# Graph network kernel on one core: gathered window codes, joint one-hot tiles, rotating PSUM banks, y by two blocks

**Trace summary.** The page is one execution under the profiler, slowest core; times in us unless marked ns, Lnnn a source line. Parts: engine busy times, 40 slices in busy tenths (PEclk is TensorE's granted clock), DMA queues, the critical chain, the costliest instruction groups (busy, mean ns, idle before and its releaser), DMA issues.

```text
span 374.2 us, 8301 instructions
## 1 busy us (share of the span) xinstructions
PE 319.7 (85%) x3034; PEld 255.9 (68%) x3034; DVE 228.6 (61%) x616; ACT 149.7 (40%) x327; POOL 36.7 (10%) x85
## 2 busy tenths in 40 slices
PE   0968998889889889888988986896999999999950
PEld 0537887879889889888988985454555656666640
DVE  2639230699879888999888643323444442455583
ACT  1124333356655753665466465531222221111411
POOL 6400401010110110011001000111110100000001
PEclk9999999999889889999988988998999999999985
DMA  5450112041242251344224200000000000000012
GB/s 106 112 153 25 42 59 70 2 142 56 87 142 58 86 140 60 100 130 136 64 86 142 73 2 0 0 2 0 2 0 1 2 1 2 0 0 2 0 42 50
DMA packets 24563, 20.35 MB, mean 54 GB/s; under 512 B 9488, under 2 KB 23601, under 8 KB 24524
## 3 DMA queue, kind: packets, MB, share of 16 engines
q1 hardware_dynamic: 18674, 14.99, 14.1%
q0 software_dynamic: 1856, 3.80, 3.6%
q10 hardware_dynamic: 3994, 1.03, 1.3%
HBM read 18.78 MB, written 1.01 MB: 53 GB/s over the span
## 4 chain that ended last, share of the span: by engine, by line
PE 68%; DVE 15%; ACT 9%; issue 3%; DMA 3%; POOL 0%; DVEq 0%; SPq 0%; ACTq 0%; PEldq 0%
PE PS L1252 16%; PE PS L1261 12%; PE PS L1222 11%; PE PS L1336 9%; PE PS L1377 5%; PE PS L1381 4%; ACT big L1042 3%; PE PS L1242 3%; ACT X L1021 2%; PE PS L1392 2%; DVE rdeg L716 2%; DMA big<-in_dst,big 2%; DVE work L782 1%; PE PS L1366 1%; PE PS L1233 1%
## 5 line engine op out<-in xcount | busy, mean ns | idle before, releaser
L1042 ACT ACTIVATE big<-PS 128x500 f16<-128x500 f32 (+2 forms) x163 | 83.6, 571 | 67.5 <-PE PS L1222 67.0
L716 DVE TENSOR_TENSOR rdeg<-work,rdeg 128x1008 bf16<-128x1008 bf16 (+1 forms) x127 | 81.9, 684 | 20.8 <-PE PS L1222 11.8
L1336 PE MATMUL PS<-big,work 125*128 125x500 f16 (+1 forms) x350 | 69.2, 350 | 0.0
L1252 PE MATMUL PS<-work 128*64 128x25 f32 x1000 | 66.7, 223 | 0.0
L1252 PEld LDWEIGHTS PS<-work 128*64 128x64 f32 x1000 | 64.1, 145 | 3.2 <-issue 0.9
L1336 PEld LDWEIGHTS PS<-big,work 125*128 125x128 f16 x350 | 31.9, 96 | 32.0 <-issue 0.3
L1222 PE MATMUL PS<-rdeg 128*128 128x125 bf16 x401 | 38.8, 250 | 15.3 <-ACT big L1042 10.8
L1261 PE MATMUL PS<-work,big 125*125 125x129 f16 x625 | 51.1, 251 | 0.0
L1261 PEld LDWEIGHTS PS<-work,big 125*125 125x125 f16 x625 | 49.6, 168 | 0.0
L1222 PEld LDWEIGHTS PS<-rdeg 128*128 128x128 bf16 x401 | 29.5, 113 | 21.2 <-ACT big L1042 8.4
L835 DVE TENSOR_TENSOR work<-work,PS 125x256 f32<-125x256 f32 (+1 forms) x14 | 5.5, 392 | 52.2 <-ACT work L1126 52.1
(11 more groups left out here) (204 smaller groups left out, 310.3 us busy)
## 6 DMA issues: line engine op xcount, KB each, us to landing
work<-in_edge_attr SPq DMA_DIRECT2D x101, 128.0 KB, 2.3
work<-in_edge_attr POOLq DMA_DIRECT2D x24, 128.0 KB, 2.9
X<-in_x ACTq DMA_DIRECT2D x1, 781.2 KB
out<-work SPq DMA_DIRECT2D x1, 500.0 KB
out<-work SPq DMA_DIRECT2D x1, 250.0 KB
big<-in_dst SPq DMA_DIRECT2D x1, 207.5 KB
big<-in_src SPq DMA_DIRECT2D x1, 207.5 KB
key_scratch<-big SPq DMA_DIRECT2D x1, 207.5 KB
```

The costliest lines, as they stand in the source:

```text
L716: v.tensor_tensor(two[:, 0:m, 0:KW].rearrange("p g (k t) -> p g k t", t=2), codes[:, bass.ds(it * SG + first, m), :].unsqueeze(2).to_broad ...
L1042: act.activation(a3_unit(it, u, n), bank(UBANK[u % 5], n * P).rearrange("p (g s d) -> p s g d", g=n, d=GD), ACT.Copy).then_inc(unit_free, 1)
L1252: ins = mm(PS[H:128, 5, s * SD:(s + 1) * SD], ering[:, s, c, :], one_e[:, s, c, :], start=(c == 0), stop=(c == SC - 1))
L1336: ins = mm(bank(S % 2, w), parts[S // NT][0:P, s, :], a3_tile(t, s)[0:P], start=(s == 0), stop=(s == NB - 1))
```

**Timings so far.**

| what | value |
|---|---|
| median of 3 runs | 375.33 us |
| the profiled execution, its own time | 375.83 us |
| its span in the trace | 374.2 us |
| PE busy | 319.7 us (85%) |
| DVE (VectorE) busy | 228.6 us (61%) |
| ACT (ScalarE) busy | 149.7 us (40%) |
| 0 to 19 us: PE / DVE / ACT busy | 9.43 / 8.56 / 2.72 us |
| 100 to 150 us: PE / DVE / ACT busy | 46.53 / 43.10 / 28.43 us |
| 255 to 360 us: PE / DVE / ACT busy | 99.94 / 49.09 / 22.14 us |
| chain that ended last: PE / DVE / ACT | 68% / 15% / 9% |

**Reference program.**

```python
# N = 3125 nodes, H = 64, E = 53125 edges sorted by dst (every node has an edge to itself)
h = x @ W.T
x = layernorm(x + segment_sum(h[src], dst) / max(cnt, 1))
h = x
for t in range(2):
    a = concat([h[dst], h[src], e], axis=1) @ W_msg[t] + b_msg[t]
    act = segment_sum(a, dst) / max(deg, 1)
    h = gru_cell(act, h, W_ih[t], W_hh[t], b_ih[t], b_hh[t])
out = layernorm(x + h)
```

**Patch.**

- The windows of src and dst are gathered for all 625 groups, and the codes of the last 500 are made from them like those of the first 125; the key, its DRAM copy and the integer operations on it are gone.
- The window starts of the first 125 groups are looked for ahead of those of the rest; x is loaded in two halves, behind the first gather.
- A batch's low and high one-hot tiles stand side by side in one buffer and are written by one VectorE operation.
- The five PSUM banks of the units go round over step boundaries (unit number modulo 5), where before each step began at the first bank; a unit waits for the one five before it.
- Two blocks of x are transposed at once, and y is made for two blocks at once with a block-diagonal weight.
- Edge features, y tiles and first-layer blocks are placed otherwise between the batches; the first batch no longer waits for the second round's weights.
- The layer norm's mean and variance come from one `bn_stats` over two interleaved blocks (each half's count, mean and sum of squares) instead of a `bn_stats` and a `bn_aggr` per block; the square root is scaled by 1/64.

```diff
+            sp.wait_ge(kwin0_in, 2 * 16)
+            sp.dma_start(X0[0:P, 0:XHALF, :], x.rearrange("(b p) f -> p b f", p=P)[:, 0:XHALF, :]).then_inc(x_in[0], 16)
             sp.wait_ge(estart_ready, 1)
-            sp.wait_ge(kwin0_in, 2 * 16)
             load_windows(0, 0, SS_SP, False)
-            sp.wait_ge(key_ready, 1)
-            sp.dma_start(key_dram.rearrange("(p c) -> p c", c=EC), key[0:P, :]).then_inc(key_out, 16)
...
+            def gather(into, whole, j, landed):
+                pool.indirect_dma_start(out=into, out_offset=None, in_=whole.rearrange("(n o) -> n o", o=1),
+                                        in_offset=bass.IndirectOffsetOnAxis(ap=ptr_i[0:P, j:j + 1], axis=0)
+                                        ).then_inc(landed, 16)
+            gather(sw_i[0:P, 0, :], src, 0, kwin0_in)
+            gather(dw_i[0:P, 0, :], dst, 0, kwin0_in)
             pool.wait_ge(ptrs_ready, 2)
-            pool.indirect_dma_start(out=ewin_i[0:P, :], out_offset=None, in_=dst.rearrange("(n o) -> n o", o=1),
-                                    in_offset=bass.IndirectOffsetOnAxis(ap=ptr_i[0:P, 5:6], axis=0)
-                                    ).then_inc(ewin_in, 16)
+            gather(ewin_i[0:P, :], dst, 5, ewin_in)
+            for j in range(1, 5):
+                pool.wait_ge(ptrs_ready, 3 if j < 3 else 4)
+                gather(sw_i[0:P, j, :], src, j, kwin_in)
+                gather(dw_i[0:P, j, :], dst, j, kwin_in)
...
-            pool.wait_ge(key_out, 16)
-            key_rows = key_dram.rearrange("(n o) -> n o", o=1)
-            for j in range(1, 5):
-                pool.wait_ge(ptrs_ready, 3)
-                pool.indirect_dma_start(out=kwin[0:P, j, :], out_offset=None, in_=key_rows,
-                                        in_offset=bass.IndirectOffsetOnAxis(ap=ptr_i[0:P, j:j + 1], axis=0)
-                                        ).then_inc(kwin_in, 16)
...
+            passed(slice(0, P))
+            picks(slice(0, P))
+            passed(slice(P, 6 * P))
...
+            picks(slice(P, 6 * P))
             count(1)
             pointers(5, 6)
-            for n in range(2, 6):
-                count(n)
-            pointers(1, 5)
+            count(2)
+            count(3)
+            pointers(1, 3)
...
+            def low_codes(j):
+                ch.done(v.tensor_scalar(hw[0:P, j, :], sw_i[0:P, j, :], 1.0 / P, -(P - 1) / 2.0 / P, ALU.mult, ALU.add))
+                ch.done(v.tensor_scalar(hw[0:P, j, :], hw[0:P, j, :], MAGIC, -MAGIC, ALU.add, ALU.add))
+                ch.done(v.scalar_tensor_tensor(lo_w[0:P, j, :], hw[0:P, j, :], -float(P), sw_i[0:P, j, :],
+                                               ALU.mult, ALU.add))
+                dve.sem_inc(wcodes_ready, 1)
+            def fifths(j):
+                ch.done(v.tensor_scalar(qw[0:P, j, :], dw_i[0:P, j, :], 0.2, -0.4, ALU.mult, ALU.add))
+                ch.done(v.tensor_scalar(qw[0:P, j, :], qw[0:P, j, :], MAGIC, -MAGIC, ALU.add, ALU.add))
+                ch.done(v.scalar_tensor_tensor(hw[0:P, j, :], hw[0:P, j, :], float(GD), dw_i[0:P, j, :],
+                                               ALU.mult, ALU.add))
+            def high_codes(j, n):
+                ch.done(v.scalar_tensor_tensor(hw[0:P, j, :], qw[0:P, j, :], float(NB * GD - GD), hw[0:P, j, :],
+                                               ALU.mult, ALU.add))
+                ch.done(v.tensor_tensor(hi_w[0:P, j, :], hw[0:P, j, :],
+                                        gcol[0:P, j].unsqueeze(2).to_broadcast([P, n, WIN]), ALU.subtract))
+                dve.sem_inc(wcodes_ready, 1)
+            dve.wait_ge(consts, 26)
             dve.wait_ge(kwin0_in, 2 * 16)
-            ch.done(v.tensor_scalar(hw[0:P, :], sw_i[0:P, :], 1.0 / P, -(P - 1) / 2.0 / P, ALU.mult, ALU.add))
-            ch.done(v.tensor_scalar(hw[0:P, :], hw[0:P, :], MAGIC, -MAGIC, ALU.add, ALU.add))
-            ch.done(v.scalar_tensor_tensor(lo_w[0:P, :], hw[0:P, :], -float(P), sw_i[0:P, :], ALU.mult, ALU.add))
-            dve.sem_inc(wcodes_ready, 1)
-            ch.done(v.tensor_scalar(qw[0:P, :], dw_i[0:P, :], 0.2, -0.4, ALU.mult, ALU.add))
-            ch.done(v.tensor_scalar(qw[0:P, :], qw[0:P, :], MAGIC, -MAGIC, ALU.add, ALU.add))
-            ch.done(v.scalar_tensor_tensor(hw[0:P, :], hw[0:P, :], float(GD), dw_i[0:P, :], ALU.mult, ALU.add))
-            ch.done(v.scalar_tensor_tensor(hw[0:P, :], qw[0:P, :], float(NB * GD - GD), hw[0:P, :], ALU.mult, ALU.add))
-            ch.done(v.tensor_scalar(hi_w[0:P, :], hw[0:P, :], gcol[0:P, 0:1], None, ALU.subtract))
-            dve.sem_inc(wcodes_ready, 1)
+            low_codes(slice(0, 1))
+            fifths(slice(0, 1))
+            high_codes(slice(0, 1), 1)
+            count(4)
+            count(5)
+            pointers(3, 5)
...
+            def pair_stats(y, b):
+                if b + 1 < NB:
+                    two = y[0:P, b:b + 2, :].rearrange("p b f -> p f b")
+                else:
+                    two = y[0:P, b, :].unsqueeze(2).to_broadcast([P, H, 2])
+                return v.bn_stats(mv[0:P, b:b + 2, :].rearrange("p b s -> p (b s)"), two)
...
-                ch.done(v.tensor_scalar(gsum[0:P, 0:n, :], S[:, :, H:2 * H], 1.0 / LO, None, ALU.mult))
-                ch.add(v.reciprocal(rnode[0:P, sl], rnode[0:P, sl]))
-                v.tensor_tensor(gsum[0:P, 0:n, :], gsum[0:P, 0:n, :], S[:, :, 0:H], ALU.add).then_inc(gcn_done, 1)
+                ch.wait()
+                ch.done(v.reciprocal(rnode[0:P, sl], rnode[0:P, sl]))
+                v.tensor_tensor(gsum[0:P, 0:n, :], S[:, :, 0:2 * H], rnode[0:P, sl].unsqueeze(2).to_broadcast([P, n, 2 * H]),
+                                ALU.mult).then_inc(gcn_done, 1)
                 dve.wait_ge(gcn_done, i + 1)
-                ch.wait()
-                for k in range(n):
-                    b = 2 * i + k
-                    ch.add(v.scalar_tensor_tensor(X0[0:P, b, :], gsum[0:P, k, :], rnode[0:P, b:b + 1], X0[0:P, b, :],
-                                                  ALU.mult, ALU.add))
-                ch.wait()
-                for k in range(n):
-                    ch.add(v.bn_stats(gst[0:P, k, :], X0[0:P, 2 * i + k, :]))
-                ch.wait()
-                for k in range(n):
-                    ch.add(v.bn_aggr(mv[0:P, 2 * i + k, :], gst[0:P, k, :]))
-                ch.wait()
+                ch.done(v.tensor_tensor(X0[0:P, sl, :], X0[0:P, sl, :], gsum[0:P, 0:n, 0:H], ALU.add))
+                ch.done(v.scalar_tensor_tensor(X0[0:P, sl, :], gsum[0:P, 0:n, H:2 * H], 1.0 / LO, X0[0:P, sl, :],
+                                               ALU.mult, ALU.add))
+                ch.done(pair_stats(X0, 2 * i))
                 dve.sem_inc(gvar_ready, 1)
...
+                if (0, 3) <= at <= (1, 3):
+                    y_rest(6 * it + i - 3)
                 if at == (0, 5):
-                    y_rest(2)
-                    y_rest(3)
+                    dve.wait_ge(kwin_in, 8 * 16)
+                    low_codes(slice(1, 5))
                 if at == (1, 0):
-                    y_rest(4)
+                    fifths(slice(1, 5))
                 if at == (1, 1):
-                    y_rest(5)
-                    y_rest(6)
-                if at == (1, 5):
-                    dve.wait_ge(win_t, 3)
-                    low_codes(slice(P, NG), bank(4, 4 * P))
-                if at == (2, 0):
-                    high_codes(slice(P, NG))
+                    high_codes(slice(1, 5), 4)
...
-                if it >= 2 and i == 1:
+                if it >= 2 and i == 0:
                     gcn_take(it - 2)
-                if it >= 2 and i == 5:
+                if it >= 2 and i == 4:
                     gcn_scale(it - 2)
...
-                for two, codes in ((one_lo[i % 3], lo2), (one_hi[i % 3], hi2)):
-                    v.tensor_tensor(
-                        two[:, 0:m, 0:KW].rearrange("p g (k t) -> p g k t", t=2),
-                        codes[:, bass.ds(it * SG + first, m), :].unsqueeze(2).to_broadcast([128, m, KW // 2, 2]),
-                        iota_k[:, 0:KW].rearrange("p (k t) -> p k t", t=2).unsqueeze(1).to_broadcast([128, m, KW // 2, 2]),
-                        ALU.is_equal).then_inc(one_ready, 1)
-            def one_es(it, ns):
+                v.tensor_tensor(
+                    one[i % 3][:, 0:2 * m, 0:KW].rearrange("p g (k t) -> p g k t", t=2),
+                    codes[:, it * SG + first:it * SG + first + m, :, :].rearrange("p g c t -> p (g c) t").unsqueeze(2
+                        ).to_broadcast([128, 2 * m, KW // 2, 2]),
+                    iota_k[:, 0:KW].rearrange("p (k t) -> p k t", t=2).unsqueeze(1).to_broadcast([128, 2 * m, KW // 2, 2]),
+                    ALU.is_equal).then_inc(one_ready, 1)
...
-                    if i == 2:
-                        one_es(it, ns)
+                    if i == 1:
+                        one_es(it, 0)
+                    if i == 3 and ns > 5:
```

(184 more changed lines are left out.)

143 lines of the change are left out of this document (52 added, 91 removed).

**Predicted.** The prediction took TensorE to bound the build loop, with VectorE coming close after the change. Its terms gave 375 - 20 (loop) - 8 (ahead) - 4 (step 0) - 4 (steps 1 to 2) - 1 (behind) = 338 us, range 327 to 352.

**Outcome.** The kernel now needs 9.1% less time.

| | before | after |
|---|---|---|
| median, four runs each | 375.37 us | 341.37 us |
| ratio, 95% interval | | 0.9094, 0.9042 to 0.9145 |
| span of the profiled execution | 374.2 us | 340.1 us |

The account below looks back on a forecast made before the run.

Parts of the forecast that it names:

- The loop, 20 us for eleven steps: Build loop: without most of TensorE's 1.8 us hold and up to 1.5 us slow pace, steps fall from 13.8 to 11.9 us.
- The banks as what removes the hold: End of each build step: PSUM banks that go round, with spread copies, remove most of TensorE's 1.8 us hold.
- the units' copies spread: End of each build step: ScalarE's unit copies spread out, named beside the banks for removing most of the 1.8 us hold.
- VectorE as the next limit, 11.5 to 12 us a step: Build loop: TensorE alone would want about 10.5 us a step, VectorE an estimated 11.5 to 12 us.
- Ahead of the loop, 8 us: Before the build loop: gather 2 us, shorter first search 1 us, overlap with the weights' matmuls 5 us.
- the first batch goes at 32.11: Before the loop: first batch said to wait for the second round's weight copies and VectorE's one-hots behind; 5 us to gain.
- The 3 us of the search and the gather: Before the loop: gather no longer sharing queues with x saves 2 us, a shorter first search 1 us.
- The overlap of 5 us: Before the loop: second-round weight copies and VectorE's one-hots overlap with the weights' matmuls, saving 5 us.
- Step 0 and the passage to step 2, 4 and 4 us: Step 0: pairing y and half the transposes gone, 4 us; between steps 1 and 2: shorter wait for key codes, 4 us.
- pairing y saves little: Step 0: y costs 2.00 us a tile; pairing saves little, but with half the transposes gone 4 us.
- Behind the loop, 1 us: After the build loop: rounds bound by TensorE stay as they are; at most 1 us from the last norm.
- My rival: Build loop: many short VectorE waits keep TensorE slow, step about 17 us, time near 400 us; chance of slower 0.05.

**Why the prediction was right, and where it was not.**

The change took the kernel from 375.37 to 341.37 us (ratio 0.9094); I had said 338, 327 to 352. The main cause is TensorE's pace: in the build loop and in step 0 the kernel before ran for long stretches at 1.2 GHz, and the change lets it run at 2.4 GHz. TensorE is busy 297.2 us instead of 319.7 with nearly the same matmuls, 22.5 of the 34.1 us that the span lost; the rest is time in which it waited. The number came near partly by luck: the term ahead of the loop was 5.5 us too large, and those for steps 0 and 1 and for the part behind the loop were 3 us too small. The terms, one by one:

- **The loop, 20 us for eleven steps: 19.4 us for the ten steps 2 to 11; the mechanism right, the sizes off against each other.** It was read as a hold of TensorE at each step's end, where it waits for free PSUM banks, with a slow stretch behind it. Both were there. But the hold leaves TensorE idle for 0.43 and 0.65 us, 1.1 us a step and not 1.8, as four matmuls run between the two waits. And the slow stretch follows it only in six of steps 3 to 11 in the kernel before (13.7 to 13.8 us each); in the other three the hold stands too and the clock does not fall (12.4 us each). So a fall costs 1.3 us, about 8 of the 16 us that steps 3 to 11 gained. Without hold and falls a step takes TensorE 11.2 us, where I had estimated 10.5. I had put every step at 13.8 us before and 11.9 after; steps 3 to 11 average 13.3 and 11.5.
- **The banks as what removes the hold: only half right.** Put alone into the kernel before, banks that go round bring 12 us (361.54 beside 373.34 us). In the changed kernel, going back to fixed banks costs nothing (342.03 us), and going back to TensorE's old order besides costs little if anything (343.08 us; steps 3 to 11 are 1.6 us longer). With these two undone, putting ScalarE's two normalizing operations (0.65 us) back between the last unit copies of a step brings the hold, the falls of the clock and the step of 13.7 us back: 362.85 us. So the change removed the hold twice over, by the banks and by where ScalarE normalizes. I had named "the units' copies spread" in passing and given the banks the credit. The earlier normalization was not put alone into the kernel before.
- **VectorE as the next limit, 11.5 to 12 us a step: right for three of the ten steps.** The three that carry the input checks take 11.9 to 12.1 us and are VectorE's; five take 11.2 us and are TensorE's, and two lie between. The joint one-hot operation takes 1.205 us (1.23 estimated). With two operations again the kernel took 346.2 us, 4.8 more: steps 3 to 11 lost 3.9 us, and step 0 lost 5.5, as TensorE's clock fell in it behind 1.55 us of idle time. The Trainium skill, "VectorE: DVE Perf Modes", in the section on the TRN2 errata, says that an operation from SBUF pays a fixed extra latency, so that many small ones pay it each time. The trace agrees, with 0.15 us saved by each join of two. Of the 16 us that steps 3 to 11 gained (119.74 to 103.76), banks alone brought 9.6 (110.11), with VectorE then busy 18.89 of 20 us; the other 6.4 came with the rest of the change.
- **Ahead of the loop, 8 us: wrong, 2.5 us at the first batch and 0.6 us at the second.** The step that failed is "the first batch goes at 32.11". That batch was the second; the first stood at 29.87 us. The 3 us of the search and the gather were there: VectorE starts on the gathered windows at 15.65 us, before at 19.27, and its first one-hots are ready at about 23.7 us, before at 29.8. The overlap of 5 us was not: TensorE has its two rounds of weight matmuls ahead of the first batch in its own order, and these now bind. The second of them started at 22.29 us and starts at 21.98, and the first batch follows at 27.35. The second batch still waits for the second round's weights in a roundabout way: the edge windows are transposed only when these are copied (28.41 us), and VectorE turns them into codes (29.55, 0.69 us) ahead of the second batch's one-hots (30.27, 1.22 us).
- **Step 0 and the passage to step 2, 4 and 4 us: the sum near, the parts wrong.** Step 0 gained 12.3 us and step 1 lost 2.4. I wrote that pairing y saves little "as the columns stay". They stay, and at the same low clock a y tile goes only from 2.00 to 1.82 us; but TensorE was at 1.2 GHz through the whole of step 0 though it was busy 29.6 of 30 us (the same edge matmul takes 0.11 us there and 0.066 after), and with pairs it is at 2.4 GHz from 35 us on. With x and y by one block again, and nothing else undone, step 0 takes 32.95 us and the kernel 354.66. The loss in step 1 has its place in the trace: TensorE waits 1.48 us at about 50 us for VectorE, which has eight code operations ahead of the one-hots, and is at half clock from 52 to 63 us. No run took that apart.
- **Behind the loop, 1 us: 2.2 us.** The stretch from step 12 to the end went from 159.18 to 156.96 us. In five other versions of the changed kernel, all with its code behind the loop, it took 154.5 to 158.4 us, so a difference of this size is not shown to come from the change.

The Trainium skill, "TensorE: Matmul & The Clock Gate", in the section on psum-queue depth-cycling, tells of a kernel whose short idle times between groups of matmuls, while it cycles through PSUM banks, make the clock go down and up again. This case agrees in part: in the changed kernel with fixed banks and TensorE's old order, the clock fell behind 0.44 and 0.66 us of idle time in each step from step 4 on when ScalarE normalized late in the step, and with one wait of 0.44 us, when it normalized early, it did not fall. But idle time alone does not tell when it falls: in three steps of the kernel before, two with the same waits and one with 0.30 and 0.65 us, there was no fall behind them, and in the kernel before with only the banks going round, waits for VectorE of 1.0 to 1.4 us had none either, while in the changed kernel with only the banks fixed one wait of 0.61 us had a fall behind it. My rival, that many short waits on VectorE would keep TensorE slow throughout, did not come true; in the changed kernel's loop a wait on VectorE had a slow stretch behind it only in step 1.

**What to carry to other kernels.**

Read TensorE's pace from the duration of one and the same matmul in different stretches, not only from the clock line and the busy share: here 30 us of nearly unbroken work ran at half pace. Where a hold ends on a chain of two copies with something else between them, ask for each element of the chain what would remove it; two remedies can cover each other, and then undoing one shows nothing. And see which number of a batch a row shows before a term is built on it.

**What the hardware showed that I had not expected.**

- In the kernel before, TensorE with f32 matmuls and transposes that use 64 of the 128 rows or columns among the others stayed at the pace of 1.2 GHz for all of step 0, in which it was busy 29.61 of 30 us (30 to 60 us). With two blocks at a time it was at 2.4 GHz from 35 us on, until 52 us, though it idled more (busy 26.03 of 30 us). That the half-used rows or columns are the reason is not shown.
- In the changed kernel with fixed banks, TensorE's old order and ScalarE's normalization late in the step, two waits of TensorE of 0.44 and 0.66 us, four matmuls between them, went with a fall of its clock in every step from step 4 on (granted clock 0.87 over 100 to 180 us). With the normalization early, and one wait of 0.44 us a step, the clock did not fall in the loop (1.00).
- More idle time did not mean more falls. In the kernel before, steps 7 to 9 have the hold like the others (in step 8 0.30 us in place of 0.43) and no fall; with the banks going round as the only change, TensorE waited 1.0 to 1.4 us at a stretch in four steps, and the granted clock stayed at 1.00 from 80 to 180 us. In the changed kernel with fixed banks alone, one wait of 0.61 us had a fall behind it. What decides between these cases was not found out.
